# A third state buffer, the scan ahead of the next product with B, a moved softplus rest and shorter norm chains in a fused Mamba, expert and attention kernel

**Profile.** How to read it: one execution, slowest core, us unless ns; L and a number is a source line. 1 busy time by engine, 2 the same in 40 slices (tenths; PEclk the granted TensorE clock), 3 DMA queues, 4 the chain that set the end, 5 groups by cost and what they waited for, 6 DMA issues and landing times. The chain is left out here.

```text
span 1924.2 us, 21299 instructions
## 1 busy us (share of the span) xinstructions
PE 1545.9 (80%) x7346; PEld 989.4 (51%) x7346; DVE 1551.8 (81%) x2280; ACT 1295.3 (67%) x2333; POOL 349.1 (18%) x420
## 2 busy tenths in 40 slices
PE   6364257856687899889988899879998887999998
PEld 2121033533265655556554656556565655677776
DVE  3999899889998979899898989898898999623130
ACT  3434425772487668776877768776878776776866
POOL 0001000220022112211222221212212221222222
PEclk9576567976798899899998999899998999999999
DMA  3356545784478667776778667966777776643334
GB/s 90 66 119 139 116 101 106 150 168 88 90 143 167 124 121 145 151 143 126 153 147 165 118 126 146 175 126 127 145 150 143 148 153 127 127 77 66 66 72 83
DMA packets 86698, 240.06 MB, mean 125 GB/s; under 512 B 7565, under 2 KB 34240, under 8 KB 67520
## 3 DMA queue, kind: packets, MB, share of 16 engines
q0 software_dynamic: 58320, 223.37, 61.1%
q1 hardware_dynamic: 28272, 15.34, 2.7%
HBM read 11.14 MB, written 4.19 MB: 8 GB/s over the span
## 5 line engine op out<-in xcount | busy, mean ns | idle before, releaser
L908 DVE TENSOR_TENSOR_SCAN hs<-dA,hs 128x1024 f32<-128x1024 f32 x256 | 572.5, 2278 | 4.2 <-ACT dA L561 1.2
L1310 PE MATMUL ffn_bank<-fnT,w1s 128*128 128x512 f32 x928 | 501.3, 661 | 74.4 <-ACT wout_tmp L597 44.0
L1322 PEld LDWEIGHTS ffn_bank<-w2s,hid 128*128 128x128 f32 x3328 | 418.1, 198 | 31.0 <-issue 22.0
L1322 PE MATMUL ffn_bank<-w2s,hid 128*128 128x128 f32 x3328 | 417.8, 281 | 0.0
L1270 PE MATMUL bc_bank<-bcs,sel 96*128 96x512 bf16 x512 | 224.4, 445 | 238.2 <-DVE hs L919 184.0
L605 ACT ACTIVATE hid<-ffn_bank 128x512 f32<-128x512 f32 x464 | 266.0, 598 | 145.3 <-PE ffn_bank L1310 144.3
L898 DVE TENSOR_TENSOR hs<-du,bc_bank 128x1024 f32<-128x1024 f32 x256 | 301.4, 1214 | 72.5 <-DMA ypost<-hs 48.2
L455 POOL DMA_DIRECT2D xres<-wout_tmp x256 | 240.6, 996 | 606.7 <-ACT wout_tmp L597 557.5
L1310 PEld LDWEIGHTS ffn_bank<-fnT,w1s 128*128 128x128 f32 x928 | 186.4, 210 | 291.0 <-issue 147.2
L919 DVE TENSOR_TENSOR hs<-hs,bc_bank 128x1024 f32<-128x1024 f32 x256 | 301.9, 1218 | 19.5 <-PE bc_bank L1270 15.7
L597 ACT ACTIVATE wout_tmp<-ffn_bank,wt 128x128 f32<-128x128 f32 x832 | 235.1, 382 | 88.6 <-PE ffn_bank L1322 86.3
(11 more groups left out here) (190 smaller groups left out, 1388.3 us busy)
## 6 DMA issues: line engine op xcount, KB each, us to landing
ypost<-hs POOLq DMA_DIRECT2D x128, 1024.0 KB, 7.3
xres<-wout_tmp POOLq DMA_DIRECT2D x256, 256.0 KB, 5.7
delta<-du POOLq DMA_DIRECT2D x14, 1024.0 KB, 7.8
delta<-soft POOLq DMA_DIRECT2D x7, 1024.0 KB, 12.7
piX<-in_x SPq DMA_DIRECT2D x8, 512.0 KB, 6.1
xres<-in_x SPq DMA_DIRECT2D x8, 512.0 KB, 6.0
out<-xres SPq DMA_DIRECT2D x8, 512.0 KB, 3.2
w1s<-in_w SPq DMA_DIRECT2D x1, 1024.0 KB, 6.7
```

What stands on the lines that cost most here:

```text
L908: last = nc.vector.tensor_tensor_scan(h[:, dh, :], dA[(n + q) % 3][:, dh, :], h[:, dh, :], 0.0, ALU.mult, ALU.add)
L1310: nc.tensor.matmul(ffn_bank[bank][:, :], w1s[:, e, fc * P:(fc + 1) * P], fnT[f][:, th * BANK:(th + 1) * BANK], start=True, stop=True).then ...
L1322: last = nc.tensor.matmul(ffn_bank[bank][:, tb * C:(tb + 1) * C], hid[:, v, fc, tb * P:(tb + 1) * P], w2s[:, e, fc, :], start=(fc == 0), s ...
```

**Timings so far.**

| what | value |
|---|---|
| median of three runs | 1922.72 us |
| the profiled execution: its time, and its span | 1925.91 us, 1924.2 us |
| VectorE busy over the span | 1551.8 us (81%) |
| TensorE busy, its weight loads | 1545.9 us (80%), 989.4 us (51%) |
| ScalarE busy | 1295.3 us (67%) |
| 900 to 1100 us: TensorE, VectorE, ScalarE busy of 200 us | 173.42, 181.17, 152.04 us |
| 1700 to 1800 us: TensorE, VectorE busy of 100 us | 99.35, 27.12 us |
| mean granted TensorE clock, 900 to 1100 us | 0.93 |
| `ypost<-hs` transfers, median from issue to landing | 7.3 us (128 of 1 MB) |
| `delta<-soft` transfers, median from issue to landing | 12.7 us (7 of 1 MB) |

**Reference program.**

```python
# x: (8, 1024, 128) f32; D_INNER 256, D_STATE 16, 8 experts, top 2
x = x + mamba(layernorm(x), ...)
x = x + ffn(layernorm(x), router_w, w1, w2)
x = x + attention(layernorm(x), ...)
x = x + ffn(layernorm(x), router_w, w1, w2)

# in mamba (which adds its own residual):
delta = softplus(xp[..., :1] * dt_w[:, 0] + dt_b)
dA  = exp(delta[..., None] * A)                        # 16 states
dBx = delta[..., None] * Bm[:, :, None, :] * xs[..., None]
h   = dA_t * h + dBx_t                                 # scan over 1024 steps
y_t = einsum('bdn,bn->bd', h, C_t)
y   = (ys + xs * D) * silu(z)

# in ffn: every expert on every token, then the two best weighted
h = gelu(einsum('td,edf->etf', tokens, w1))
out_all = einsum('etf,efd->etd', h, w2)
```

**Patch.** It adds a third state buffer and keeps one `du` instead of two. Per state, VectorE's order goes from product with B, scan, product with C to scan of state n, product with B of state n+1, product with C of state n, also across the border of two batches; the smaller work between keeps its order and follows the new neighbours. The spread products on TensorE follow that order and run on across the border. The softplus parts use a tile `aux`, which shares its place with the attention's `wch` and `wsq`; the exponential is added first, the logarithm is taken at the end of slot A1 and added second, and the rest is made and added half a slot later. The Newton step has three operations in place of four, the statistics five small ones in place of six.

```diff
-        du = [sb(f"du{i}", [P, DH, T]) for i in range(2)]
+        du = sb("du", [P, DH, T])
-        hs = [sb(f"hs{i}", [P, DH, T]) for i in range(2)]
+        hs = [sb(f"hs{i}", [P, DH, T]) for i in range(3)]
-        wch = sb("wch", [P, T])
-        wsq = sb("wsq", [P, T])
+        aux = sb("aux", [P, 2, T])
+        wch, wsq = aux[:, 0, :], aux[:, 1, :]
...
+        def b_use(j, th):
+            return th if j == 0 else 2 * TH * j - TH + th
+        def c_use(j, th):
+            return 2 * TH * j + (2 * TH if j < NS * NB - 1 else TH) + th
...
             def add_delta(b, q, part):
-                if part == 0:
-                    pool.wait_ge(soft_ready, b + 1)
-                else:
+                if part > 0:
                     pool.wait_ge(delta_added, 16 * (3 * (b - 1) + part))
-                if part == 2:
-                    pool.wait_ge(rest_signed, b)
-                src = soft if part == 1 else du[q]
+                pool.wait_ge((m_act, soft_ready, rest_signed)[part], b if part == 2 else b + 1)
+                src = soft if part == 0 else aux
...
-                        if slot == "A2" and j == 0 and has(i, -1):
+                        if slot == "A2" and j == 1 and has(i, -1):
                             add_delta(i + 1, 1 - q, 2)
...
+            def prep_log(b, i):
                 act.wait_ge(m_act, b + 1)
-                nc.scalar.activation(du[q][:, :, :], soft[:, :, :], ACT.Ln, bias=1.0).then_inc(soft_ready, 1)
+                if has(i, 2):
+                    act.wait_ge(side_full, side_use(i, S_AOUT[TH - 1]) + 1)
+                nc.scalar.activation(aux[:, :, :], soft[:, :, :], ACT.Ln, bias=1.0).then_inc(soft_ready, 1)
...
             def newton(step, r, q, t):
                 step(nc.vector.tensor_tensor(t, r, r, ALU.mult))
-                step(nc.vector.tensor_tensor(t, t, q, ALU.mult))
-                step(nc.vector.tensor_scalar(t, t, -0.5, 1.5, ALU.mult, ALU.add))
-                step(nc.vector.tensor_tensor(r, r, t, ALU.mult))
+                step(nc.vector.scalar_tensor_tensor(out=t, in0=t, scalar=-0.5, in1=q, op0=ALU.mult, op1=ALU.mult))
+                step(nc.vector.scalar_tensor_tensor(out=r, in0=t, scalar=1.5, in1=r, op0=ALU.add, op1=ALU.mult))
...
             def prep_one(b, q):
-                dve.wait_ge(delta_added, 16 * (3 * (b - 1) + 1))
-                nc.vector.tensor_scalar(du[q][:, :, :], soft[:, :, :], 1.0, -1.0, ALU.add, ALU.add).then_inc(soft_one, 1)
+                dve.wait_ge(delta_added, 16 * (3 * (b - 1) + 2))
+                nc.vector.tensor_scalar(aux[:, :, :], soft[:, :, :], 1.0, -1.0, ALU.add, ALU.add).then_inc(soft_one, 1)
...
             def times_b(b, q, n):
                 j = NS * b + n
-                if j >= 2:
-                    dve.wait_ge(hc_added, (j - 1) * 16)
+                if j >= 3:
+                    dve.wait_ge(hc_added, (j - 2) * 16)
...
                 def state(part, n):
-                    if has(i, 0):
+                    if has(i, 0) and n < NS:
                         part(i, q, n)
+                    if has(i, 0) and n == NS and p:
+                        part(i + 1, q1, 0)
...
-                    state(times_b, n0)
+                    state(scan, n0)
                     if mslot == "A2" and m:
                         norm(a_step, xm, i, LN_FFN2)
...
                     if mslot == "A1" and m:
                         head_softmax(a_step, i)
                     if mslot == "A3" and m:
                         route_top(a_step, i, 1)
-                    state(scan, n0)
+                    state(times_b, n0 + 1)
...
                     state(times_c, n0)
...
-                    state(times_b, n1)
+                    state(scan, n1)
...
-                    state(scan, n1)
...
+                    if slot == "A3" and p:
+                        prep_du(i + 1, q1)
+                    if slot == "A2" and p:
+                        prep_one(i + 1, q1)
+                    state(times_b, n1 + 1)
...
-                        ahead = 8 * s + unit + AHEAD
-                        uses = range(AHEAD + 1) if ahead == AHEAD else range(ahead, min(ahead + 1, BC_USES))
-                        if has(i, 0):
-                            for use in uses:
-                                spread(i, q, use // (2 * TH), use % (2 * TH))
+                        ahead = 8 * len(SLOTS) * i + 8 * s + unit + AHEAD
+                        first = 0 if ahead == AHEAD else ahead
+                        for use in range(first, min(ahead + 1, SPREADS)):
+                            spread(use)
```

More of the change, by code:

```diff
@@ L239, in hybrid_kernel @@
         N_LOADS = 16
-        BC_USES = 2 * TH * NS
+        SPREADS = 2 * TH * NS * NB
         P_CONV = TH
@@ L426, in add_delta @@
             def add_delta(b, q, part):
-                if part == 0:
-                    pool.wait_ge(soft_ready, b + 1)
-                else:
+                if part > 0:
                     pool.wait_ge(delta_added, 16 * (3 * (b - 1) + part))
-                if part == 2:
-                    pool.wait_ge(rest_signed, b)
-                src = soft if part == 1 else du[q]
+                pool.wait_ge((m_act, soft_ready, rest_signed)[part], b if part == 2 else b + 1)
+                src = soft if part == 0 else aux
                 nc.gpsimd.dma_start(delta[q][:, :, :], src[:, :, :], accum_op=ALU.add).then_inc(delta_added, 16)
             def sum_states(b, q, n):
+                j = NS * b + n
                 if n == 0:
                     pool.wait_ge(yinit, b + 1)
[L441 to L444, removed]
+                pool.wait_ge(bc_free, 1 + c_use(j, TH - 1) + 1)
+                if j > 0:
+                    pool.wait_ge(hc_added, 16 * j)
+                nc.gpsimd.dma_start(ypost[q][:, :, :], hs[j % 3][:, :, :], accum_op=ALU.add).then_inc(hc_added, 16)
             def add_expert(i, f, g, v):
@@ L534, in prep_soft @@
                 nc.scalar.activation(soft[:, :, :], soft[:, :, :], ACT.Exp, scale=-1.0).then_inc(m_act, 1)
+            def prep_log(b, i):
                 act.wait_ge(m_act, b + 1)
-                nc.scalar.activation(du[q][:, :, :], soft[:, :, :], ACT.Ln, bias=1.0).then_inc(soft_ready, 1)
+                if has(i, 2):
+                    act.wait_ge(side_full, side_use(i, S_AOUT[TH - 1]) + 1)
+                nc.scalar.activation(aux[:, :, :], soft[:, :, :], ACT.Ln, bias=1.0).then_inc(soft_ready, 1)
             def sign_rest(b, q):
                 act.wait_ge(soft_one, b)
-                nc.scalar.activation(du[q][:, :, :], du[q][:, :, :], ACT.Copy, scale=-1.0).then_inc(rest_signed, 1)
+                nc.scalar.activation(aux[:, :, :], aux[:, :, :], ACT.Copy, scale=-1.0).then_inc(rest_signed, 1)
             def prep_end(b, q):
@@ L556, in decay @@
                 j = NS * b + n
[L558 to L561, removed]
+                if j >= 3:
+                    act.wait_ge(scanned, j - 2)
+                nc.scalar.activation(dA[j % 3][:, :, :], delta[q][:, :, :], ACT.Exp,
                                      scale=Aneg[:, n:n + 1]).then_inc(dA_ready, 1)
@@ L664, in head_softplus @@
                     act.wait_ge(m_act, 1)
-                logd = nc.scalar.activation(du[0][:, :, cols], soft[:, :, cols], ACT.Ln, bias=1.0)
+                logd = nc.scalar.activation(aux[:, :, cols], soft[:, :, cols], ACT.Ln, bias=1.0)
                 logd.then_inc(head_soft if th == 0 else soft_ready, 1)
@@ L781, in step @@
                                 norm_turned(i, LN_FFN2, 1)
-                        if slot == "A2" and n % 2 == 0 and p:
+                        if slot == "A2" and n % 2 == 1 and p:
                             sign_rest(i + 1, 1 - q)
@@ L785, in step @@
                         weigh_expert(i, f, g, 3)
+                    if slot == "A1" and p:
+                        prep_log(i + 1, i)
                     if slot == "B1" and p:
@@ L837, in stats @@
                 step(last)
-                nc.vector.tensor_tensor(mu, stat[:, :, 1], stat[:, :, 4], ALU.add)
                 step(nc.vector.tensor_tensor(t, stat[:, :, 1], stat[:, :, 4], ALU.subtract))
                 nc.vector.tensor_tensor(var, stat[:, :, 2], stat[:, :, 5], ALU.add)
+                nc.vector.scalar_tensor_tensor(out=mu, in0=t, scalar=-0.5, in1=stat[:, :, 1], op0=ALU.mult, op1=ALU.add)
                 step(nc.vector.tensor_tensor(t, t, t, ALU.mult))
-                nc.vector.tensor_scalar(mu, mu, 0.5, None, ALU.mult)
                 step(nc.vector.scalar_tensor_tensor(out=var, in0=t, scalar=C / 4.0, in1=var, op0=ALU.mult, op1=ALU.add))
@@ L879, in prep_one @@
             def prep_one(b, q):
-                dve.wait_ge(delta_added, 16 * (3 * (b - 1) + 1))
-                nc.vector.tensor_scalar(du[q][:, :, :], soft[:, :, :], 1.0, -1.0, ALU.add, ALU.add).then_inc(soft_one, 1)
+                dve.wait_ge(delta_added, 16 * (3 * (b - 1) + 2))
```

(57 more changed lines are left out.)

**Effect.** Change in run time: +3.6%.

The change made the kernel slower: 1996.22 us median (four runs, 1996.16 to 1998.34) against 1926.24 us for the kernel before beside it, a ratio of 1.0364 with a 95% interval of 1.033 to 1.0398. The profiled execution has a span of 1996.6 us, against 1924.2 us.

A forecast was written before the change was run, and what follows sets the result against it. VectorE's state loop was taken to set the pace until about 1700 us. Savings of 48 and 8 us make 56, less 12 leaves 44; about 60% let through takes 26 us off 1922.7: 1897 us, range 1868 to 1925.

The forecast's parts named there:

- The step that failed: TensorE's share: work between states comes one scan or product pair after the releasing spread; about 60% of 44 us let through, 26 us.
- The way to slower that was named: TensorE stalls at transposes and projections for later small work, 2.4 us in four slots of eight batches: 77 us, about 1944 us.
- slower as a whole: Whole kernel: slower than before, chance 0.13, beside 0.73 for faster by over 0.5% and 0.14 for within 0.5%.
- The state buffer: VectorE's product with B waits for its buffer, 48.2 us in 14 waits; nearly all expected to go with three buffers and new order.
- The norm chains: VectorE's norms: one dependent operation of 0.17 us fewer in 26 Newton and 27 statistics chains, about 8 us saved.
- The softplus rest: Moved VectorE operation waits for the second delta addition, about 1.7 us in each of seven batches: 12 us lost.
- the waits for spreads: VectorE's products waiting for TensorE's spreads, 23.2 and 15.7 us: expected to stay, two product pairs still following against three banks.

**Why the prediction was wrong.**

The forecast was 1897 us: 56 us of waits and small operations saved, 12 us of them lost again to a moved softplus operation, and of the 44 us left about 60%, 26 us, let through by TensorE. 1996.22 us was measured.

**The main cause.** Exchanging scan and products in VectorE's program also moved the small work that stood between them, one scan (4.5 us) or one pair of products (2.35 us) later against the spreads, the products on TensorE that hand the rows of B and C to VectorE. TensorE is then held at projections and transposes that need this work, 99.0 us in all, and the spreads behind them come late: VectorE waits 196.5 us for them between 200 and 1700 us, against 38.9 us before. With the order, the buffers and the softplus parts of the change kept and only the small work put back, the kernel took 1900.13 us, 96 us less; with the old order of products and the small work at the new places it took 2010.81 us. The profiled spans of the change and of the kernel with the places put back differ by 97.5 us, and TensorE's time divides them up: 60.6 us more waits for VectorE's small work (99.0 against 38.4), 26.5 us more busy time for the same matmuls (1563.9 against 1537.4, at a mean granted clock of 0.873 against 0.891), and 9.4 us more waits for ScalarE's hidden tile of the expert network (72.2 against 62.8). That is 96.5 us; other waits moved by some us either way, and TensorE's waits for VectorE to free one of the three PSUM banks that the spreads write stayed (170.0 against 174.0). How much each single hold costs is not shown: with the spreads of the change issued one unit earlier, the waits for the small work fell from 99.0 to 34.6 us, but the time only by 30 us, since the waits for a free bank for the spreads rose from 170.0 to 240.3 us. The Trainium skill says in "PSUM — Partial Sum Buffer", section "Engine vs sequencer instructions", that matmuls start and complete in program order; the trace agrees, with a spread that started at 1020.66 us behind a projection held for 3.92 us.

**The step that failed.** The prediction saw that the work between the states "now comes one scan or one product pair later than the spread that released TensorE", but treated it as a tax on the gain: 60% let through, 18 us lost. It was a cost of its own, of 96 us. The way to slower that was named, TensorE stalling at its transposes and projections, is what happened; it was priced at 77 us, set against 56 us saved where 24 us were gained, and slower as a whole was given a chance of 0.13. The profile of before had a warning: TensorE already waited about 31 us at just these places, and VectorE 38.9 us for spreads.

**The state buffer: right in size, not in what did it.** VectorE's 48.2 us of waits for a state buffer went to nothing. The prediction gave this to three buffers and the new order together; with three buffers and the old order these waits are gone too.

**The norm chains: right.** The prediction expected about 8 us from shorter norms (its 53 operations of 0.17 us make 9.0 us). With order and places as before, VectorE has 64 operations less and was busy 1544.1 us in place of 1551.8 us, 7.7 us less.

**The softplus rest: wrong, without weight.** It was priced at 12 us for waiting on the second of the additions into `delta`; it waits 0.8 us over the whole span. At one place, the operation came 17 us after the issue, not 11.

**What the change without the shift is worth: near, and partly by luck.** With order and places as before, the buffers, the softplus parts and the norm chains gave 21 us (1903.36 against 1924.53 us); with the new order at the old places it was 24 us. The prediction's 26 us lie near, but it came to them by taking off 12 us that did not come and a guessed 18 us that stood for the shift as well. In the kernel with order and places as before it was the waits for spreads, which the prediction held to stay as they were, that took back 33 us (73.1 us over the span in place of 39.7 us). That a VectorE which no longer waits for a buffer gets to the spreads earlier would fit this; no run shows it by itself.

**What to carry to other kernels.**

When two engines work in program order and pace each other through a few banks, moving one engine's main operations also moves all its small operations against the other engine's program. Keep the small work at the same distance from the hand-over that releases the other engine, here by putting it before the operation that took its neighbour's place, and look for engines that already wait at those points. Vary the order and the places separately: here the places were worth 96 us in the new order and 107 us in the old, and the order, at the old places, nothing clear of the intervals.

**What the runs showed of the hardware.**

Here a stall of TensorE cost more than its length. In one slot of the kernel after, TensorE stands for 3.92 us before an attention projection, until 1017.46 us. These are windows before, in and behind that wait; TensorE's granted clock is the first number behind those of the engines:

```profile
core 0: us, PE busy (x) PEld busy (x) DVE busy (x) ACT busy (x) POOL busy (x), PEclk, DMA share, GB/s
1004.70:1011.60 6.90, 6.14 (x53) 5.84 (x52) 6.39 (x15) 6.62 (x11) 1.70 (x2) 1.00 0.58 114
1013.60:1017.46 3.86, 0.00 (x1) 0.04 (x1) 3.71 (x4) 3.86 (x10) 1.65 (x2) 1.00 0.97 193
1017.46:1021.00 3.54, 3.54 (x17) 3.48 (x18) 0.00 (x0) 0.98 (x1) 0.07 (x1) 0.55 1.08 208
```

Before the wait the clock is granted in full, 2.4 GHz, and within the wait it is still shown so; behind it, with TensorE busy without a break, the mean is 0.55, so nearly all of that stretch is at the lower level, 1.2 GHz. From 1021 to 1025 us it is back at 0.97. The matmuls show the same: from 1018.10 us on a pair of the projection took 0.63 us, where it took 0.39 us before the wait. The Trainium skill, "TensorE: Matmul & The Clock Gate", section "What's actually happening", says that the default is the throttled clock and that activity releases it; the trace agrees, since the lower rate sets in within 0.7 us of the end of the idle stretch and the full one comes back while TensorE works. In the kernel with the places put back, with a wait of 0.81 us at this place, the pairs behind the first stayed at 0.39 us.

This is where TensorE's 26.5 us of longer busy time fit in. Of them, 21.0 us lie in five groups of projections and transposes into the side bank, the kind that stands behind such waits (152.7 against 131.7 us for the same matmuls); the other groups, some up and some down, make up the rest. How many of the 26.5 us come from the clock was not separated.
